# Head norm of a gated linear attention: sums of squares and factors by VectorE in 32x32 blocks instead of by TensorE

## The diff under test

After the gate VectorE turns `og` in 32x32 blocks into `ogt`: a block of 32 features by 32 tokens becomes 32 tokens by 32 features, so a head's 32 features lie along the free dimension. ScalarE squares `ogt`, VectorE sums 32 elements at a time, GpSimd takes the power as before, VectorE multiplies `ogt` by the factors (broadcast along 32 elements) and turns the product back into `og`. TensorE's `ss` and `heads_back`, ScalarE's `wide`, and the matrix of ones go away. `og` has one buffer now, so the gate of a group waits until the group before it has been split into its two parts (`ot`). The sums move in the order of stages from the next group to the end of their own (`norm_factors`).

```diff
-            og = s1("og", [P, 2, N])
-            osq = s1("osq", [P, C, P])
-            rs_wide = osq
+            og = s1("og", [P, N])
+            ogt = s1("ogt", [P, C * J, HD])
+            osq = s1("osq", [P, C * J, HD])
...
                     if g == 0:
                         st += q + scores
                     else:
-                        st += scores + [("ss", b, g - 1)] + q
+                        st += scores + q
...
-                    if g >= 1:
-                        st.append(("wide", b, g - 1))
...
                     st.append(("k",) + later)
                     if g >= 1:
-                        st.append(("heads_back", b, g - 1))
+                        st.append(("turned_back", b, g - 1))
...
-                    st += [("gated", b, g), ("k_turned",) + later, ("prep", b, (1, 3, 4, 6)[g])]
+                    st += [("gated", b, g), ("k_turned",) + later, ("norm_factors", b, g), ("prep", b, (1, 3, 4, 6)[g])]
...
# ScalarE
-                        nc.scalar.activation(osq[:], og[:, a[0] % 2, :].rearrange("p (c s) -> p c s", c=C), ACT.Square
-                                             ).then_inc(sq_ready, 1)
+                        act.wait_ge(ogt_ready, b * G + a[0] + 1)
+                        nc.scalar.activation(osq[:], ogt[:], ACT.Square).then_inc(sq_ready, 1)
...
# TensorE
                     if c == 0:
-                        pe.wait_ge(ss_done, 1 + b * G + g)
+                        pe.wait_ge(og_done, 1 + b * G + g)
                         pe.wait_ge(probs_done, 1 + J * (b * G + g + 1))
...
-                        for c in range(C):
-                            mm = nc.tensor.matmul(bank[4][:, c * J:(c + 1) * J], osq[:, c, :], head_rows[:],
-                                                  start=True, stop=True)
...
-                        for c in range(C):
-                            mm = nc.tensor.transpose(bank[5][:, c * P:(c + 1) * P], rs_wide[:, c, :], ident[:])
...
# VectorE
                     elif name == "gated":
                         if g == 0:
                             dve.wait_ge(wlo_done, V_LO + 2 + K)
+                            dve.wait_ge(wo_ps, 1 + b * C)
+                        else:
+                            dve.wait_ge(ot_done, b * G + g)
...
-                        nc.vector.scalar_tensor_tensor(out=og[:, g % 2, :], in0=gt[:],
+                        nc.vector.scalar_tensor_tensor(out=og[:], in0=gt[:],
                                                        scalar=1.0, in1=bank[4][:], op0=ALU.add, op1=ALU.mult
                                                        ).then_inc(og_done, 1)
-                    elif name == "ss":
+                        dve.wait_ge(og_done, 1 + b * G + g + 1)
+                        nc.vector.transpose(ogt[:].rearrange("p t e -> p (t e)"), og[:]).then_inc(ogt_ready, 1)
+                    elif name == "norm_factors":
                         g = a[0]
-                        dve.wait_ge(ss_ps, b * G + g + 1)
-                        nc.vector.tensor_scalar(ss_e[:, g, :], bank[4][:, 0:C * J], EPS * GROUP_SCALE, None, ALU.add
+                        n = b * G + g + 1
+                        dve.wait_ge(sq_ready, n)
+                        nc.vector.tensor_reduce(ss_raw[:, g, :], osq[:], AX_X, ALU.add).then_inc(ss_summed, 1)
+                        dve.wait_ge(ss_summed, n)
+                        nc.vector.tensor_scalar(ss_e[:, g, :], ss_raw[:, g, :], EPS * GROUP_SCALE, None, ALU.add
                                                 ).then_inc(ss_done, 1)
-                    elif name == "heads_back":
+                    elif name == "turned_back":
                         g = a[0]
-                        dve.wait_ge(bc_ps, 1 + b * G + g + 1)
-                        nc.vector.tensor_tensor(og[:, g % 2, :], og[:, g % 2, :], bank[5][:], ALU.mult
-                                                ).then_inc(bc_done, 1)
+                        dve.wait_ge(rs_ready, b * G + g + 1)
+                        nc.vector.tensor_tensor(ogt[:], ogt[:], rs[:, g, :].unsqueeze(2).to_broadcast([P, C * J, HD]),
+                                                ALU.mult).then_inc(ogt_scaled, 1)
+                        dve.wait_ge(ogt_scaled, b * G + g + 1)
+                        nc.vector.transpose(og[:], ogt[:].rearrange("p t e -> p (t e)")).then_inc(bc_done, 1)
```

More of the change, by code:

```diff
@@ L134, in build @@
             kdec_t = s1("kdec_t", [P, H])
-            head_rows = s1("head_rows", [P, J])
             ramp_p = s1("ramp_p", [P, 1])
@@ L148, in build @@
             xy = s1("xy", [P, C, D])
+            ss_raw = s1("ss_raw", [P, G, C * J])
             ss_e = s1("ss_e", [P, G, C * J])
@@ L166, in build @@
             g2raw = raw[:, 1, :]
-            diff_i = osq[:, 0, :].bitcast(I32)
-            diff = osq[:, 1, :]
+            diff_i = osq[:, 0:J, :].rearrange("p t e -> p (t e)").bitcast(I32)
+            diff = osq[:, J:2 * J, :].rearrange("p t e -> p (t e)")
             ramp_i = qd[:, 0, 0, :].bitcast(I32)
@@ L182, in build @@
                 sem("wqk_hi_done"), sem("wqk_lo_done"), sem("wvo_hi_done"), sem("wg_hi_done"), sem("wlo_done"))
-            ident_zero, head_rows_step, wg1_zero = sem("ident_zero"), sem("head_rows_step"), sem("wg1_zero")
+            ident_zero, wg1_zero = sem("ident_zero"), sem("wg1_zero")
             wv_lo_done = sem("wv_lo_done")
@@ L195, in build @@
             sc_ps, probs_done, pv_done, og_done = sem("sc_ps"), sem("probs_done"), sem("pv_done"), sem("og_done")
-            state_step, sq_ready, ss_ps, ss_done = sem("state_step"), sem("sq_ready"), sem("ss_ps"), sem("ss_done")
-            rs_ready, rs_wide_done, bc_ps, bc_done = sem("rs_ready"), sem("rs_wide_done"), sem("bc_ps"), sem("bc_done")
+            state_step, ogt_ready, sq_ready = sem("state_step"), sem("ogt_ready"), sem("sq_ready")
+            ss_summed, ss_done, rs_ready = sem("ss_summed"), sem("ss_done"), sem("rs_ready")
+            ogt_scaled, bc_done = sem("ogt_scaled"), sem("bc_done")
             oth_done, ot_done, wo_ps, y_done = sem("oth_done"), sem("ot_done"), sem("wo_ps"), sem("y_done")
@@ L280, in outputs_and_values @@
                 g = G - 1
-                return [("v", nb, 0), ("ss", b, g), ("g1", nb), ("wide", b, g), ("v", nb, 1), ("prep", b, 7),
-                        ("v", nb, 2), ("heads_back", b, g), ("ot", b, g), ("v", nb, 3), ("out", b, 0), ("stats", b, 0), ("prep", b, 8),
+                return [("v", nb, 0), ("g1", nb), ("v", nb, 1), ("prep", b, 7),
+                        ("v", nb, 2), ("turned_back", b, g), ("ot", b, g), ("v", nb, 3), ("out", b, 0), ("stats", b, 0), ("prep", b, 8),
                         ("out", b, 1), ("stats", b, 1), ("norm", b, 0), ("out", b, 2), ("stats", b, 2), ("norm", b, 1),
@@ L301, in last_batch @@
                     ("X", "ctx")] + st[ctx:] + [
-                    ("X", "qk"), ("ss", b, g - 1), ("scores", b, g), ("probs", b, g), ("state", b, g), ("prep", b, 5),
-                    ("wide", b, g - 1), ("X", "en", 0, 1), ("heads_back", b, g - 1), ("values", b, g, 0),
+                    ("X", "qk"), ("scores", b, g), ("probs", b, g), ("state", b, g), ("prep", b, 5),
+                    ("X", "en", 0, 1), ("turned_back", b, g - 1), ("values", b, g, 0),
                     ("values", b, g, 1), ("X", "soft", 0, 1), ("ot", b, g - 1), ("values", b, g, 2), ("gate", b, g),
                     ("values", b, g, 3), ("prep", b, 6), ("gated", b, g),
-                    ("X", "x1t", 0, 1), ("ss", b, g), ("X", "en", 2, 3), ("X", "soft", 2, 3), ("wide", b, g),
-                    ("prep", b, 7), ("X", "x1t", 2, 3), ("heads_back", b, g), ("ot", b, g), ("X", "at", 0, 1),
+                    ("X", "x1t", 0, 1), ("norm_factors", b, g), ("X", "en", 2, 3), ("X", "soft", 2, 3),
+                    ("prep", b, 7), ("X", "x1t", 2, 3), ("turned_back", b, g), ("ot", b, g), ("X", "at", 0, 1),
                     ("X", "at", 2, 3), ("prep", b, 8),
@@ L1138, in stage @@
                             qdec[:, g, :].unsqueeze(1).to_broadcast([P, C - 1, P]), ALU.mult).then_inc(qd_ready, 1)
-                    elif name == "ss":
+                    elif name == "norm_factors":
                         g = a[0]
-                        pool.wait_ge(ss_done, 1 + b * G + g + 1)
+                        pool.wait_ge(ss_done, b * G + g + 1)
                         nc.gpsimd.tensor_tensor(rs[:, g, :], ss_e[:, g, :], neg_half[:], ALU.pow).then_inc(rs_ready, 1)
@@ L1223, in stage @@
                     elif name == "gated":
-                        n = b * G + a[0] + 1
-                        act.wait_ge(og_done, 1 + n)
-                        nc.scalar.activation(osq[:], og[:, a[0] % 2, :].rearrange("p (c s) -> p c s", c=C), ACT.Square
-                                             ).then_inc(sq_ready, 1)
+                        act.wait_ge(ogt_ready, b * G + a[0] + 1)
+                        nc.scalar.activation(osq[:], ogt[:], ACT.Square).then_inc(sq_ready, 1)
```

(23 more changed lines are left out.)

## What the kernel has to compute

```python
...
o, _ = lightning_attn(q, k, v, log_decay)
o = o.reshape(b, n, d)
gate = jnp.einsum('bnk,kd->bnd', jnp.einsum('bnd,dk->bnk', x, Wg1), Wg2)
...
o = o * jax.nn.sigmoid(gate)
og = o.reshape(b, n, num_heads, hd)                      # hd = 32
og = og * jax.lax.rsqrt(jnp.mean(og * og, axis=-1, keepdims=True) + EPS)
return og.reshape(b, n, d) * w
...
return jnp.einsum('bnd,de->bne', o, Wo)
```

## Where the time went without the edit

| | before |
|---|---|
| median of three runs | 679.79 us |
| profiled execution, its own time | 677.62 us |
| its span | 675.9 us |
| TensorE matmuls busy | 645.6 us (96%) |
| VectorE busy | 379.5 us (56%) |
| ScalarE busy | 224.6 us (33%) |
| GpSimd busy | 315.0 us (47%) |
| chain that ended last, TensorE's share | 89% |

### One profiled run, no edit

How to read it: one execution, slowest core, us unless ns; L and a number is a source line. 1 busy time by engine, 2 the same in 40 slices (tenths; PEclk the granted TensorE clock), 3 DMA queues, 4 the chain that set the end, 5 groups by cost and what they waited for, 6 DMA issues and landing times.

```text
span 675.9 us, 12334 instructions
## 1 busy us (share of the span) xinstructions
PE 645.6 (96%) x4689; PEld 421.8 (62%) x4700; DVE 379.5 (56%) x725; ACT 224.6 (33%) x442; POOL 315.0 (47%) x323
## 2 busy tenths in 40 slices
PE   3999999999999999987989999999999999999996
PEld 2877687777876787765755555555554556544444
DVE  3654627553565536567777754467554675535434
ACT  5433430444124421355624521135211353103310
POOL 1967544757364645845633323343233432325333
PEclk9999999999999999998999999999999999999998
DMA  6413212321133103621031011020010100001001
GB/s 207 135 49 111 79 32 93 109 79 45 55 101 100 55 16 104 164 80 32 16 129 59 1 26 38 32 62 0 16 47 19 44 0 0 0 16 48 0 1 62
DMA packets 29391, 38.19 MB, mean 57 GB/s; under 512 B 8880, under 2 KB 13232, under 8 KB 29360
## 3 DMA queue, kind: packets, MB, share of 16 engines
q1 hardware_dynamic: 27584, 37.25, 17.7%
q10 hardware_dynamic: 1776, 0.53, 0.3%
HBM read 29.39 MB, written 8.39 MB: 56 GB/s over the span
## 4 chain that ended last, share of the span: by engine, by line
PE 89%; DVE 4%; ACT 2%; issue 2%; DMA 1%; POOL 1%; ACTq 0%; DVEq 0%; POOLq 0%; SPq 0%
PE bank L768 22%; PE bank L1314 14%; PE bank L782 12%; PE bank L689 10%; PE bank L1325 6%; PE bank L1417 6%; PE bank L704 3%; PE bank L1279 3%; PE bank L1350 3%; PE bank L1389 2%; PE bank L1284 2%; PE bank L1360 1%; PE bank L1334 1%; PE bank L1300 1%; PE bank L1402 1%
## 5 line engine op out<-in xcount | busy, mean ns | idle before, releaser
L768 PE MATMUL bank<-x2t_hi,wgu 128*128 128x512 f16 x384 | 145.7, 379 | 0.8 <-DVE fu L925 0.8
L768 PE MATMUL bank<-x2t_lo,wgu 128*128 128x512 f16 x384 | 145.5, 379 | 0.0
L583 POOL TENSOR_TENSOR fu_lo<-fu,fu_hi 128x512 f16<-128x512 f32 x48 | 55.8, 1163 | 135.2 <-ACT fu_hi L649 135.0
L1119 POOL TENSOR_TENSOR raw<-raw,magic 128x512 f32<-128x512 f32 x36 | 46.1, 1281 | 76.5 <-DVE magic L1496 76.5
L782 PE MATMUL bank<-wdn,fu_lo 128*128 128x512 bf16 (+1 forms) x204 | 73.5, 366 | 0.6
L655 ACT ACTIVATE th<-bank,tanh_scale 128x512 f32<-128x512 f32 x48 | 33.0, 688 | 119.6 <-PE bank L768 119.6
L782 PE MATMUL bank<-wdn,fu_hi 128*128 128x512 bf16 (+1 forms) x193 | 69.3, 366 | 0.0
L768 PEld LDWEIGHTS bank<-x2t_hi,wgu 128*128 128x128 f16 x384 | 37.5, 98 | 46.9 <-issue 3.5
L768 PEld LDWEIGHTS bank<-x2t_lo,wgu 128*128 128x128 f16 x384 | 37.6, 98 | 41.7
L920 DVE SCALAR_TENSOR_TENSOR tu<-th,bank 128x512 f32<-128x512 f32 x48 | 32.9, 686 | 35.6 <-ACT th L655 35.6
L1142 POOL TENSOR_TENSOR rs<-ss_e,neg_half 128x16 f32<-128x16 f32 x16 | 48.0, 3002 | 1.2 <-DVE ss_e L1546 1.1
(11 more groups left out here) (195 smaller groups left out, 1438.7 us busy)
## 6 DMA issues: line engine op xcount, KB each, us to landing
xy<-in_x_dram SPq DMA_DIRECT2D x32, 256.0 KB, 3.6
x_scratch<-xy SPq DMA_DIRECT2D x16, 256.0 KB, 2.1
x1n<-x_scratch SPq DMA_DIRECT2D x16, 256.0 KB, 2.8
out_dram<-y SPq DMA_DIRECT2D x16, 256.0 KB, 2.0
raw<-in_L_ffn_gate_w_dram SPq DMA_DIRECT2D x12, 256.0 KB, 2.7
raw<-in_L_ffn_up_w_dram SPq DMA_DIRECT2D x12, 256.0 KB, 2.7
raw<-in_L_ffn_down_w_dram SPq DMA_DIRECT2D x12, 256.0 KB, 2.6
cn<-in_ctx_dram SPq DMA_DIRECT2D x4, 512.0 KB, 4.9
```

The lines of the kernel that those rows point to most:

```text
L583: nc.gpsimd.tensor_tensor(fu_lo[:, f, :], fu[:, f % 2, :], fu_hi[:, f, :], ALU.subtract).then_inc(flo_done, 1)
L768: mm = nc.tensor.matmul(bank[first_bank + f % 2][:], wgu[:, w, k, f * P:(f + 1) * P], xt[:, k, :], start=(k + q == 0), stop=(k == K - 1 an ...
L1119: nc.gpsimd.tensor_tensor(piece, piece, magic[:, r % 2, :], ALU.add).then_inc(raw_added, 1)
```

## Timing with the edit

Run time went up by 1.1%.

The changed kernel takes 686.49 us (median of 4 runs, 686.29 to 686.82) against 679.05 us before beside it; the ratio is 1.011, with a 95% interval of 1.0088 to 1.0133. It is slower by about 1%, where 659 us were forecast. The profiled execution's span went from 675.9 to 684.7 us.

The account below looks back on a forecast made before the run. TensorE was taken to set the pace, VectorE drawing level in groups with two preparations. From 679.8 us, 26 us at most came off (21.8 of pitch plus idle of 2.2 and 2.4) and 5 came back: 659 us, range 652 to 670.

Parts of the forecast that it names:

- what TensorE is relieved of: Sums of squares and turning back leave TensorE: 0.92 and 0.44 us, 1.36 us a group, 21.8 us over 16 groups.
- the price of the transpose: VectorE's 128x512 block transpose, priced by no row, put at the 0.686 us of another operation of this shape.
- the size of VectorE's time in a group with two weight preparations: VectorE's 7.1 us plus 2.1 gives 9.2; two stops of about 0.7 us make 10.6, level with TensorE's 10.6.
- the multiplication stays: VectorE's multiplication by the factors remains, so only two block transposes and a reduce were added per group.
- TensorE's shadow: In a steady group TensorE is busy all 11.99 us; every other engine, GpSimd with 9.04 us included, works behind it.
- what comes back: TensorE waiting for probabilities in groups with two weight preparations returns about 5 us of the gain in all.
- order in ScalarE's queue: Rival in a follow-up: ScalarE's order alone holds the tanh back; about 23 us return, 663 to 668 us; no chance given.
- the clock: Follow-up theory: the 0.50 clock after each TensorE wait costs 1.7 us; 10 us come back, 675 to 678 us.
- the last batch: Given no term of its own; the forecast counted 1.36 us a group in all 16 groups alike.
- the 26 us that were counted as a gain: Most that TensorE could gain: 21.8 us of removed matmul pitch plus idle times of 2.2 and 2.4 us.
- TensorE's pauses ahead of the removed matmuls: TensorE's idle 2.2 and 2.4 us ahead of the sums and the turning back were to go with them.

## Afterwards

### Why the prediction was wrong

**The main cause.** The loop runs over three batches of four groups of heads. In groups 1 and 3 VectorE prepares two pieces of feed-forward weights and also finishes the output of the group before. There VectorE became the engine that sets the pace, because GpSimd's work beside it holds its operations up: two additions per weight preparation, and a multiplication queued behind them. With those additions taken off GpSimd, and all the VectorE work of the change left in, the changed kernel takes 666.0 us instead of 686.5. On the kernel before, the same substitution gives 680.4 against 677.7 us. With the additions kept and the second preparation moved out of these groups, the changed kernel takes 668.7 us. So the 20.5 us belong to the additions and the change together, not to either. (The substitution leaves out the rounding of the weights and gives ScalarE a copy of 0.6 us per preparation.) The forecast would have been missed without this too, but not its direction: with the substitution on both sides the change gains 14.4 us, where 21 were forecast.

**Right: what TensorE is relieved of.** The forecast was 0.92 + 0.44 = 1.36 us a group by pitch, the time from one matmul's start to that of the next piece of work; that is 5.4 us for the four groups of an iteration. With the additions off GpSimd on both sides, an iteration of the loop falls from 73.76 to 68.80 us, by 5.0.

**Right: the price of the transpose.** It was put at 0.686 us, the length of another operation of that shape, and takes 0.71 us; the reduce takes 0.69.

**Wrong, and the step that failed: the size of VectorE's time in a group with two weight preparations.** It was put at 9.2 us of work and 10.6 us with two stops for ScalarE, level with the 10.6 us left for TensorE. The trace shows 12.06 us of work in a group of 13.92 us. Of the 2.9 us too little, the two operations of the second preparation make about 1.5 (0.90 + 1.42 us, where 0.86 were counted), the product with the factors 0.8 (1.49 us, where 0.69 were counted), and the low part of the output 0.7 (1.68 us instead of the 0.94 shown for it in this group before). With the additions off GpSimd the group takes 10.84 us, near the 10.6 forecast. So the sum had the right operations and took their lengths from a kernel in which two things were otherwise. The multiplication took one input from PSUM and now takes both from SBUF, so "the multiplication stays" was not true of its price. And one pair of GpSimd's additions ran beside the probabilities, where now the power, moved to the end of its group, goes ahead of it and it falls upon the second preparation. Both moves could be read from the diff and the timeline of before, and the hold-up itself stood there in small: the low part, with two inputs in SBUF, took 0.80 us on average, and 0.69 with the additions off GpSimd. GpSimd's 9.04 us of work in such a group were in view, and the forecast took them to lie in TensorE's shadow.

The Trainium skill describes this on the page SBUF — State Buffer, in the section Who interferes with whom: VectorE and GpSimd share a pair of SBUF ports as an exclusive lock, and a VectorE instruction with two SBUF inputs, or a tensor_scalar in its two-port mode, has to wait for a GpSimd instruction that reads SBUF, or the other way round. The trace agrees for the product and the low part (0.68 to 1.49 and 1.68 us), for the preparation (0.43 to 1.42 us), and for an operation with one SBUF input that is not named there (the transpose, 0.71 us beside a GpSimd addition). It does not agree for GpSimd's power, which has both inputs in SBUF: inside its 3.17 us the preparation's second operation ran at its undisturbed 0.43 us.

**Wrong by size: what comes back.** Of the gain, about 5 us were expected to be lost again, as TensorE waiting in these groups for the probabilities (the scores weighted by decay on VectorE). In the loop 21.9 us were lost: three iterations should have fallen by 16.3 us and rose by 5.6. The wait was also elsewhere than forecast: VectorE's lateness went through ScalarE, where the gate's tanh stands behind the high part of the output, to TensorE's turning of the next group's keys (six waits of 1.9 to 2.1 us). The order in ScalarE's queue is not the cause: with the high part moved behind the tanh, TensorE waited for the decayed keys instead, and the kernel took 695.9 us.

**Not the cause: the clock.** After five of these six waits TensorE's granted clock is at 0.50 (1.2 GHz) for 3.4 us or more. With the waits filled by matmuls that nobody reads, the clock stays at 1.00 there, and the kernel takes 684.9 us, 1.6 less. Time on TensorE is worth little while VectorE is behind.

**Wrong: the last batch.** Of the 26 us that were counted as a gain, four groups' 5.4 us and the 4.6 us of TensorE's pauses ahead of the removed matmuls were to come from the last batch, which is interleaved with the cross attention: 10 us less. It takes 3.4 us more (84.0 to 87.4), 13 us off its share of the forecast. With the additions off GpSimd it takes 86.2 us, and the kernel before with the same substitution 85.2: nothing is gained here without the hold-up either. A pause ahead of a removed operation didn't go with it here, since what TensorE does next waits for the same engines. TensorE's longest waits there, in the timelines of the kernel before and after:

```profile
309.37 1.05 PE L1389 MATMUL bank<-head_rows,osq 128*128 128x4 f32 x8 [2.17 <-ACT osq L1226]
```

```profile
319.41 1.59 PE L703 MATMUL bank<-ident,x1n 128*128 128x128 f32 x8 [3.65 <-DVE x1t_lo L828]
```

The sums filled a gap behind the square. Now TensorE waits 3.65 us at that place, for the low part of the cross attention's next operand, whose high part ScalarE takes behind the same square; and the square has one transpose of 0.71 us more ahead of it. That this is the reason is read from the two traces and wasn't tried alone, so this part of the miss stays open.

### What to carry to other kernels

When work moves from the engine that sets the pace to one with slack, price the whole queue of the receiving engine in the busiest group with its operands where they will lie after the change: an input that moves from PSUM to SBUF can change the price of an operation whose shape stays. An engine that nobody waits for can still take the slack away: before GpSimd's work is shifted by even 2 or 3 us, look in the timeline at which VectorE operations it will then stand beside. Here VectorE's busy share was only 64% over the span, and in the group that counted it was 12.06 of 13.92 us.

### What the runs showed of the hardware that was not expected

A GpSimd operation that adds or multiplies two inputs lengthens a VectorE operation beside it by up to its own rest. Beside an addition of 128x512 the low part, with both inputs in SBUF, goes from 0.68 to 1.68 us, and the one-input preparation from 0.43 to 1.42 us; beside the multiplication of 128x384 the product, with both inputs in SBUF, goes from 0.68 to 1.49 us. GpSimd is held up as well (1.71 us for an addition of 1.28 us that started under the product). The transposes (0.711 to 0.714 us in all 32 instances) and the products that read PSUM (the probabilities, 0.678 to 0.692 us in all 64) show nothing of it.

GpSimd's power on 128x16 elements, 3.17 us long and with both inputs in SBUF, does not hold VectorE up: in the changed kernel the preparation's second operation started at 200.89 us, 0.43 us into the power, and took 0.43 us, the same as undisturbed.
